# A key projection split round the first turned maxima, and the first scan unit's inputs made in another order and on other engines

**Profiler page.** The page is one execution under the profiler, slowest core; times in us unless marked ns, Lnnn a source line. Parts: engine busy times, 40 slices in busy tenths (PEclk is TensorE's granted clock), DMA queues, the critical chain, the costliest instruction groups (busy, mean ns, idle before and its releaser), DMA issues. The chain is left out here.

```text
span 192.8 us, 3668 instructions; the slowest of 8 cores (192.2 to 192.8 us)
## 1 busy us (share of the span) xinstructions
PE 176.3 (91%) x1304; PEld 154.8 (80%) x1304; DVE 152.9 (79%) x351; ACT 117.4 (61%) x253; POOL 65.5 (34%) x73
## 2 busy tenths in 40 slices
PE   7999999968889899999999888989899899999993
PEld 7887757548778699968936788989799698999993
DVE  2668589276969877978898999999999877999941
ACT  3365787984747644640577999785860069867330
POOL 5270456572210200003110399898986110000000
PEclk9999999999999999999999999999999999999999
DMA  6899999994000000000000700000605991000000
GB/s 154 247 314 330 315 334 322 353 338 166 2 0 3 0 0 0 3 0 0 2 0 2 221 0 2 3 2 0 228 21 170 281 297 69 3 0 3 0 0 27
DMA packets 5089, 20.31 MB, mean 105 GB/s; under 512 B 960, under 2 KB 1616, under 8 KB 3408
## 3 DMA queue, kind: packets, MB, share of 16 engines
q1 hardware_dynamic: 5072, 20.08, 32.5%
HBM read 19.94 MB, written 0.14 MB: 104 GB/s over the span
## 5 line engine op out<-in xcount | busy, mean ns | idle before, releaser
L1622 DVE TENSOR_TENSOR_SCAN m_h<-m_decay,m_u 128x256 f32<-128x256 f32 x64 | 37.5, 662 | 0.0
L1501 ACT ACTIVATE m_decay<-m_deltaT,m_A 128x256 f32<-128x256 f32 x64 | 26.6, 498 | 1.9 <-DVE m_h L1622 1.9
L221 DVE TENSOR_TENSOR experts_low<-experts,experts_high 128x768 fp32r<-128x768 f32 (+1 forms) x26 | 22.7, 902 | 0.0
L1361 PE MATMUL m_u<-m_b_diag,m_dxT 128*128 128x256 f32 x128 | 19.4, 294 | 3.2 <-DVE m_dxT L1587 2.1
L214 ACT ACTIVATE experts_high<-experts 128x768 fp32r<-128x768 f32 (+1 forms) x30 | 22.0, 794 | 0.0
L1361 PEld LDWEIGHTS m_u<-m_b_diag,m_dxT 128*128 128x128 f32 x128 | 16.3, 190 | 5.2 <-DVE m_h L1622 3.4
L1280 POOL TENSOR_TENSOR m_h<-m_h,m_C 128x512 f32<-128x512 f32 x15 | 19.1, 1291 | 3.6 <-DVE m_h L1622 3.6
L1376 PE MATMUL m_y<-m_h,identity 128*128 128x128 f32 x128 | 16.7, 276 | 0.1
L1376 PEld LDWEIGHTS m_y<-m_h,identity 128*128 128x128 f32 x128 | 15.4, 192 | 0.3 <-POOL m_h L1280 0.3
L1888 DVE SCALAR_TENSOR_TENSOR e_act<-e_up,e_share,e_silu 128x96 f32<-128x96 f32 (+2 forms) x34 | 8.9, 321 | 4.0 <-ACT e_silu L1825 2.3
L622 ACT ACTIVATE a_probsT<-a_scoresT 128x512 f32<-128x512 f32 x16 | 8.7, 595 | 3.4 <-PE a_scoresT L426 3.3
(11 more groups left out here) (386 smaller groups left out, 494.3 us busy)
## 6 DMA issues: line engine op xcount, KB each, us to landing
experts<-in_experts SPq DMA_DIRECT2D x9, 1152.0 KB, 14.9
f_gate<-in_f_gate SPq DMA_DIRECT2D x1, 1024.0 KB, 11.1
f_up<-in_f_up SPq DMA_DIRECT2D x1, 1024.0 KB, 13.6
f_down<-in_f_down SPq DMA_DIRECT2D x1, 1024.0 KB, 15.6
m_C<-c_scratch SPq DMA_DIRECT2D x1, 1024.0 KB, 5.4
wq<-in_wq SPq DMA_DIRECT2D x2, 256.0 KB, 4.6
wk<-in_wk SPq DMA_DIRECT2D x2, 256.0 KB, 5.7
m_in<-in_m_in SPq DMA_DIRECT2D x1, 512.0 KB, 16.8
```

The costliest lines, as they stand in the source:

```text
L221: eng.tensor_tensor(low[:, at], whole[:, at], high[:, at].bitcast(F32), ALU.subtract).then_inc({"dve": self.low_dve_r, "pool": self.low_po ...
L1361: mm = eng.matmul(U[k % 2][:, t * TB * NN:(t + 1) * TB * NN], dxT[:, e, t, a, :], M[:, q, t, :, :], start=(a == 0), stop=(a == 1))
L1501: op = eng.activation(dec[:, k % ND, n, :], delta[:, e, :], ACT.Exp, scale=A[:, at:at + 1])
L1622: op = eng.tensor_tensor_scan(hb[k % NB][:, n, :], dec[:, k % ND, n, :], ins[:, n, :], 0.0, ALU.mult, ALU.add)
```

**Timings so far.**

| | before |
|---|---|
| time, median of 3 runs | 194.86 us (194.84 to 194.90) |
| the profiled execution's own time | 194.57 us |
| its span, slowest core | 192.8 us |
| PE busy | 176.3 us (91%) |
| DVE busy | 152.9 us (79%) |
| ACT busy | 117.4 us (61%) |
| POOL busy | 65.5 us (34%) |
| granted TensorE clock, all cores | 0.998 to 1.0 |
| VectorE scans (L1622), 64 of them | 37.5 us |

**Reference program.**

```python
# first layer's attention, 16 heads of 16
q, k, v = (heads(x_norm @ W.T) for W in (Wq, Wk, Wv))
weights = softmax(q @ k.T / 4)
out = (weights @ v) @ Wo.T
# second layer's state-space part: E = 512 channels, N = 16 states, 256 steps
delta = softplus(x @ W_d1.T @ W_d2.T + b_d2)
Bt, Ct = x @ W_Bm.T, x @ W_Cm.T
A = -exp(A_log)
h[t] = exp(delta[t] * A) * h[t-1] + (delta[t] * x[t]) * Bt[t]
y[t] = sum_n(h[t] * Ct[t])
```

**Change tried.** In attention the second half of the key projection is split: its first half stands before the first turned maxima, its second half behind them, and behind the scores of heads 4 and 5 (both used to stand before them); two filler products go. ScalarE's pass `low_with_one(3)` over the second half's low keys moves from between the exponentials of heads 0, 1 and heads 2, 3 to behind these.

In the state-space part GpSimd makes the diagonal tiles 0, 2 and 3 (it made 2 and 3, and only after VectorE had made 0 and 1), and VectorE makes tile 1. VectorE keeps z of block 0 only, first; z of block 1 is kept after the low parts of block 0, and its delta is made after the scans of unit 0. ScalarE reads z of block 1 from PSUM, not from the kept copy. The products of every unit run high parts first, for all four stretches of time, and then the low parts; a unit that begins a block waits for the high parts, then for the low ones. The scans of unit 0 wait for one decay each. The filler products before and behind the turning of block 0 go from 4 and 5 to 3 and 2.

```diff
--- before.py
+++ after.py
@@ -466,12 +466,11 @@
             scores(2, 3)
             second_projection(2, "wq1", 0)
             second_projection(2, "wq1", 1)
-            second_projection(3, "wk1", 0)
-            second_projection(3, "wk1", 1)
             scores(4)
             scores(5)
+            second_projection(3, "wk1", 0)
             turn_max(0)
-            nm.warm(eng, PJ, 2)
+            second_projection(3, "wk1", 1)
             scoresT(0, 0)
             scores(6)
             project_v(0)
@@ -662,9 +661,9 @@
             high(3)
             exps(0, 0)
             exps(0, 1)
-            low_with_one(3)
             exps(0, 2)
             exps(0, 3)
+            low_with_one(3)
             eng.wait_ge(v_ones, 1)
             eng.wait_ge(v_ps, TT)
             eng.activation(V1[:, :, :, 0:HD], M[:, :].rearrange("p (h n c) -> p h n c", h=TT, c=HD),
@@ -1266,12 +1265,12 @@
 
                 eng.wait_ge(cin_r, e + 2 if e else 1)
                 eng.tensor_scalar(cin[:, e, OWN, 0:KC - 1], cin[:, e, 0, P:], small.carry, None, ALU.mult).then_inc(pad_r, 1)
+            eng.wait_ge(w["block_diag"][1], 16)
             eng.wait_ge(bt_r, 1)
-            eng.wait_ge(diag_dve, 2)
-            diagonal(eng, 2).then_inc(diag_pool, 1)
+            for q in (0, 2, 3):
+                diagonal(eng, q).then_inc(diag_pool, 1)
             eng.wait_ge(dl_r, 2)
             product(eng, 1).then_inc(dx_pool, 1)
-            diagonal(eng, 3).then_inc(diag_pool, 1)
             eng.wait_ge(c_in, 16)
             for k in range(UNITS - 1):
                 q = k % NQ
@@ -1347,19 +1346,21 @@
                 if k >= 2:
                     eng.wait_ge(h_r, k - 1)
                 if k == 0:
+                    eng.wait_ge(z_r, 1)
+                if k == 1:
+                    eng.wait_ge(z_act, 1)
+                    eng.wait_ge(diag_dve, 1)
+                elif k < NQ:
+                    eng.wait_ge(diag_pool, max(k, 1))
+                if k == 2:
                     eng.wait_ge(z_r, 2)
-                if k == 1:
                     eng.wait_ge(z_act, 2)
-                if k < 2:
-                    eng.wait_ge(diag_dve, k + 1)
-                elif k < NQ:
-                    eng.wait_ge(diag_pool, k - 1)
-                if q == 0:
-                    eng.wait_ge(low_r, e + 1)
-                for t in range(NBLK):
-                    for a in range(2):
-                        mm = eng.matmul(U[k % 2][:, t * TB * NN:(t + 1) * TB * NN], dxT[:, e, t, a, :],
-                                        M[:, q, t, :, :], start=(a == 0), stop=(a == 1))
+                for a in range(2):
+                    if q == 0:
+                        eng.wait_ge((high_r, low_r)[a], e + 1)
+                    for t in range(NBLK):
+                        mm = eng.matmul(U[k % 2][:, t * TB * NN:(t + 1) * TB * NN], dxT[:, e, t, a, :], M[:, q, t, :, :],
+                                        start=(a == 0 and t % 2 == 0), stop=(a == 1), skip_group_check=True)
                 mm.then_inc(u_r, 1)
 
             def sums(k):
@@ -1407,10 +1408,10 @@
             mm.then_inc(bt_ps, 1)
             z(2)
             z(3)
-            nm.warm(eng, SPARE, 4)
+            nm.warm(eng, SPARE, 3)
             turn(0)
             eng.wait_ge(w["m_out"][1], 16)
-            nm.warm(eng, SPARE, 5)
+            nm.warm(eng, SPARE, 2)
             finished = [NQ * e + 2 * NQ for e in range(KE - 1)]
             turned_after = (13, 14, 16)
             for k in range(UNITS + LAG):
@@ -1473,16 +1474,14 @@
 
             def logs(e):
 
-                if e == 0:
-                    eng.wait_ge(d2_ps, 1)
-                elif e == 1:
-                    eng.wait_ge(z_r, 1)
+                if e < 2:
+                    eng.wait_ge(d2_ps, e + 1)
                 else:
                     eng.wait_ge(z_act, 2)
                 if e >= 2:
                     eng.wait_ge(dl_r, e - 1)
                 tile = az[:, e % 2, :]
-                if e == 0:
+                if e < 2:
                     eng.activation(tile, Z[e], ACT.Abs, bias=small.b_d2[:, e:e + 1]).then_inc(az_r, 1)
                 else:
                     eng.activation(tile, delta[:, e, :], ACT.Abs).then_inc(az_r, 1)
@@ -1499,7 +1498,7 @@
                 e, q = k // NQ, k % NQ
                 at = e * NS + q * NN + n
                 op = eng.activation(dec[:, k % ND, n, :], delta[:, e, :], ACT.Exp, scale=A[:, at:at + 1])
-                if n == NN - 1:
+                if k == 0 or n == NN - 1:
                     op.then_inc(dec_r, 1)
 
             def decays(k, states=range(NN)):
@@ -1578,8 +1577,7 @@
 
             def keep_z(e):
                 eng.wait_ge(d2_ps, e + 1)
-                if e == 0:
-                    eng.wait_ge(az_r, 1)
+                eng.wait_ge(az_r, e + 1)
                 eng.tensor_scalar(delta[:, e, :], Z[e], small.b_d2[:, e:e + 1], None, ALU.add).then_inc(z_r, 1)
 
             def low(e):
@@ -1587,7 +1585,6 @@
                 eng.tensor_tensor(dxT[:, e, :, 1, :], TR[:, :].rearrange("p (k e) -> p k e", k=NBLK),
                                   dxT[:, e, :, 0, :].bitcast(F32), ALU.subtract).then_inc(low_r, 1)
 
-            keep_z(1)
             keep_z(0)
             eng.wait_ge(bt_ps, 1)
             eng.tensor_scalar(bT[:, :], TR[:, 0:NBLK * NS], 1.0, None, ALU.mult).then_inc(bh_r, 1)
@@ -1595,6 +1592,7 @@
             eng.tensor_tensor(bT[TB:P, :], TR[TB:P, 0:NBLK * NS], bT[TB:P, :].bitcast(F32), ALU.subtract).then_inc(bt_r, 1)
             def with_log(e):
 
+                eng.wait_ge(z_r, e + 1)
                 eng.wait_ge(lz_r, e + 1)
                 eng.scalar_tensor_tensor(delta[:, e, :], delta[:, e, :], 0.0, az[:, e, :], ALU.max, ALU.add).then_inc(dl_r, 1)
 
@@ -1603,27 +1601,31 @@
             product(eng, 0).then_inc(dx_r, 1)
             eng.wait_ge(w["block_diag"][1], 16)
             eng.wait_ge(bt_r, 1)
-            diagonal(eng, 0).then_inc(diag_dve, 1)
+            diagonal(eng, 1).then_inc(diag_dve, 1)
             low(0)
-            diagonal(eng, 1).then_inc(diag_dve, 1)
-            with_log(1)
+            keep_z(1)
 
             def gated(e):
                 eng.wait_ge(y_r, NQ * e + NQ)
                 eng.tensor_tensor(yT[:, e, :], Y[e % 2][:, 0:P], gate[:, e, :], ALU.mult).then_inc(yT_r, 1)
 
             for k in range(UNITS):
-                eng.wait_ge(dec_r, k + 1)
+                if k:
+                    eng.wait_ge(dec_r, NN + k)
                 eng.wait_ge(u_r, k + 1)
                 if k >= NB:
                     eng.wait_ge(y_r, k - NB + 1)
                 ins = U[k % 2][:, :].rearrange("p (t n) -> p n t", n=NN)
                 for n in range(NN):
+                    if k == 0:
+                        eng.wait_ge(dec_r, n + 1)
                     op = eng.tensor_tensor_scan(hb[k % NB][:, n, :], dec[:, k % ND, n, :], ins[:, n, :], 0.0, ALU.mult, ALU.add)
                     if k == UNITS - 1:
                         op.then_inc(scanned, 1)
                 if k < UNITS - 1:
                     op.then_inc(h_r, 1)
+                if k == 0:
+                    with_log(1)
                 if k in LOW_AFTER:
                     low(LOW_AFTER[k])
                 if k % NQ == 2 and k >= NQ + 2:
```

**Forecast.** VectorE was taken to set the state-space stage's pace: a first scan 0.88 us earlier, less 0.42 for delta, plus 0.2 for a shorter wait, gave 0.66 us; attention gave nothing. Forecast 194.2 us, range 193.75 to 194.75.

**Outcome.** New time over old: 1.0173, so slower.

| | before | changed |
|---|---|---|
| time, median | 194.88 us (194.84 to 194.92, 4 runs) | 198.75 us (197.24 to 208.05, 4 runs) |
| ratio | 1 | 1.0173, 95% interval 1.0116 to 1.0229 |
| the profiled execution | 194.57 us, cores 192.2 to 192.8 | 197.24 us, cores 194.7 to 195.4 |
| granted TensorE clock of a core | 0.998 to 1.0 | 0.982 to 1.0 |

The change made the kernel 1.7% slower. In some executions, of the kernel before too, the cores of one die show a lower clock and the time is longer; the ratios and counts here leave these out, and of the four executions above the one of 208.05 us. The other three took 197.24, 198.58 and 198.91 us.

The account below looks back on a forecast made before the run.

Parts of the forecast that it names:

- the diagonals on GpSimd as free: State-space stage: GpSimd's diagonal blocks, about 1.95 us each from 104.1, end in time for units 0, 2 and 3.
- a slowdown by GpSimd: State-space stage: GpSimd's diagonals come 0.6 us late or slow VectorE's short operations, V 0.2 us later: 195.0 us; slower 0.06.
- keeping one z less on the chain: State-space stage: z of block 0 no longer waits behind z of block 1, 0.28 us through delta, dx and its turning.
- high products first: State-space stage: four high products no longer wait for the low parts, so four instead of eight follow these: 0.6 us.
- the late delta: State-space stage: delta of block 1 now lies between the scans of units 0 and 1, giving back 0.42 us.
- the 0.46 of the sum: State-space stage: what is left of the 0.88 us earlier scan start after 0.42 us for delta of block 1.
- a timely diagonal 3: State-space stage: unit 3's products no longer wait for the last diagonal, taking 0.2 us off VectorE's 0.28 us wait.
- the earlier maxima: Attention: turned maxima about 0.75 us earlier, offset by the 0.81 us low-keys pass before V's copy: nothing, within 0.1 us.

**Why the prediction failed: a shared port, and a clock that follows the gap.**

**The main cause.** GpSimd's three diagonal tiles (B laid on diagonals, one tile for each group of states) were put beside two VectorE operations that read both inputs from SBUF: dx, the product of delta and x, and VectorE's own diagonal tile. The two engines shut each other out for whole instructions. In the changed kernel dx took 2.27 us instead of 0.69 and VectorE's diagonal 2.92 instead of 1.22. The chain to the first scan goes through both: dx must be turned, and VectorE must be done with the diagonal before it makes the low parts of the turned dx that the first unit's products need. The first scan started at 111.02 us on a core with a steady clock, 1.9 us later than before, and that core's span grew by 2.0 us (192.7 to 194.7). Moving only the diagonals in the kernel before made it 1.79% slower (198.19 us); with diagonal 0 back on VectorE and GpSimd waiting for it, all else as changed, dx and the diagonal took 0.69 and 1.22 again and the kernel took 195.41 us.

**It is a lock, not shared bandwidth.** With GpSimd's tiles cut into quarters, dx fell to 0.98 us and the diagonal to 1.63. In the changed kernel the lengths nearly add up, in turns: GpSimd's first tile ran from 104.01 to 106.08, and 0.69 more is 106.77, beside dx's measured end at 106.62; GpSimd's second and third tiles, each issued while VectorE was at work, took 2.34 and 2.88 us, where such a tile took 1.90 to 1.95 in the kernel before. The Trainium skill, page "SBUF — State Buffer", section "Who interferes with whom", says that a VectorE instruction with two SBUF inputs contends with a GpSimd instruction that reads SBUF, by an exclusive lock. This trace agrees: besides dx and the diagonal, the delta operation (two SBUF inputs) went from 0.42 to 1.40 us in the kernel with only the diagonals moved. The same section of the Trainium skill says that a VectorE instruction with at most one SBUF input, outside the modes that use two ports, doesn't contend; here the low parts (0.69) and the kept z (0.47), which have an input in PSUM and at most one tile in SBUF, kept their lengths while GpSimd worked, and so did the scans (median 0.66 in both kernels), of which the kernel before had some beside GpSimd's diagonals.

**The step that failed in the sum.** The prediction took the diagonals on GpSimd as free: 1.95 us each, in time for the units, with VectorE's operations at their old lengths. In time they were; VectorE's lengths were the step that failed. That 1.95 us had been measured while VectorE scanned, which doesn't contend, and the kernel before had kept the two apart by a wait that the diff removed. The forecast named a slowdown by GpSimd as its strongest risk but priced it at 195.0 us and gave slower 6%. The measured term is 1.58 us on dx and 1.70 on the diagonal; VectorE's idle time before the low parts (0.36 us in the kernel with the engines apart) took up a part of it, and the first scan came 2.8 us behind the forecast (108.23, measured 111.02).

**The other terms of the scan stage held.** The prediction had 0.28 us from keeping one z less on the chain, 0.6 us from high products first, and 0.42 us given back by the late delta. In the kernel with diagonal 0 back on VectorE, where the engines were kept apart, the first scan started at 108.29 us (forecast 108.23). Counted from ScalarE's pass over z of block 0 (102.59 before, 102.63 there), dx began 0.24 us earlier and the first scan 0.86. The second unit's scans began at 110.94; before, that was 109.11 plus four scans of 0.59, 111.47; so 0.53 us were ahead, beside the 0.46 of the sum. But a head start is not yet a gain: in that kernel GpSimd's diagonal 3 came late, behind the late delta, and VectorE waited 1.01 us at 116.68 instead of 0.28 at 116.43. The prediction's last 0.2 us, for a timely diagonal 3, shows in the changed kernel on the core with the steady clock: no wait shows before VectorE's low parts of block 1 any more, and these began 7.45 us behind the first scan, where it was 7.32 before. An estimate from both traces for a kernel that has the apart engines and a timely diagonal 3: 0.82 us ahead at the first scan less 0.13 is 0.69. It wasn't run, so the forecast gain of 0.66 us stays unproven.

**The clock made it worse.** While VectorE waited, so did TensorE: 1.90 us before the turning of dx and 1.30 us between high and low products. Behind these gaps the granted clock fell from full (2.4 GHz) to half (1.2 GHz), not on every core: six of eight had a mean of 0.991 or less in the profiled execution. Core 3 stood at 0.50 from 110 to 114 us. Its first scan started at 111.57, 0.55 us behind core 5's, its low parts of block 1 0.76 us behind (119.23 and 118.47), and its span was 0.7 us longer. The slowest core makes the time: in each of four executions of the kernel with the scan stage's part alone at least two cores had a clock of 0.983 or less, and it took 197.52 us, ratio 1.0138. That is 2.7 us over the kernel before, of which the steady core's 1.9 to 2.0 belong to the lock; the 0.7 left is an estimate of the clock's share, as no run held the clock without other costs: fillers in both gaps kept it at 1.0 there but took 4.6 us themselves and pushed the turning of dx back by 2 us (200.37 us).

**Attention: right on most cores, wrong for the slowest.** The prediction said that the earlier maxima would be eaten by ScalarE's pass over the low keys. They were: the maxima came 0.68 us earlier, V's copy 0.08. It left out what TensorE does meanwhile: the wait of its weight load for V grew from 0.30 to 0.97 us, with two fillers gone. With attention's part alone the median was 194.87 us, ratio 1.0014 (0.9997 to 1.0031), but four of eleven executions had a core at a clock of 0.991 and took 195.5 to 196.0 us. In a trace with such a core (of the kernel with quartered tiles, whose attention is the changed one) its clock's mean is 0.73 from 20 to 24 us, and the values take 1.94 us, where a core with the full clock takes 1.07. In the full change such a core can carry both falls: the executions of 198.58 and 198.91 us have one core of 196.8 and 197.1 us at 0.974, the others at most 195.5. That one of the two falls is attention's is inferred, not seen in a trace of those executions: attention's fall alone reads 0.991, the scan stage's mostly 0.983, and with the scan stage's part alone no core was below 0.982 or beyond 195.8 us.

**What to carry to other kernels.**

Before work is moved to GpSimd, list what VectorE runs in that stretch and how many of its inputs lie in SBUF; a GpSimd duration read beside scans or PSUM reads says nothing for a stretch with two SBUF inputs, and the wait that a diff removes may be what kept them apart. Where they must overlap, short GpSimd instructions bound each wait (dx 0.98 instead of 2.27 us), though the tile that they make then comes later. And price a longer TensorE gap by the slowest of all cores: with attention's part alone a clock that fell on one or two of eight cores moved the time in four of eleven executions, though most cores showed nothing.

**What the runs showed that I had not expected.**

Behind a wait for V of 0.77 us, where about 0.1 us lay before TensorE's matmul in the kernel before, the clock fell on some cores: with attention's part alone on 5 of the 88 cores in eleven executions, each at about 1.3 us (193.7 to 194.2 beside 192 to 193). Cutting GpSimd's tiles in quarters isn't free: a quarter took 0.61 us undisturbed, so 12 take 7.3 us, where three whole tiles at 1.90 take 5.7; and with quarters the first scan came at 109.12 us, as tile 0 was complete only at 107.79.
